# Unread matrix products in six waits at the two ends of a ViT layer

**Profiler page.** How to read it: one execution, slowest core, us unless ns; L and a number is a source line. 1 busy time by engine, 2 the same in 40 slices (tenths; PEclk the granted TensorE clock), 3 DMA queues, 4 the chain that set the end, 5 groups by cost and what they waited for, 6 DMA issues and landing times.

```text
span 1414.3 us, 39864 instructions
## 1 busy us (share of the span) xinstructions
PE 1276.2 (90%) x15492; PEld 865.5 (61%) x15492; DVE 1028.6 (73%) x1740; ACT 717.6 (51%) x2795; POOL 213.6 (15%) x436
## 2 busy tenths in 40 slices
PE   2588445899999999999999999999999999999975
PEld 2466345666666666666666666666666666666632
DVE  7878775677777777777777777777777777777632
ACT  3343263555555555555555555555555555555510
POOL 1678200111111111111111110001111111100000
PEclk9989867999999999999999999999999999999987
DMA  5379732455555555555555545555555554555321
GB/s 206 76 174 269 190 95 46 91 114 113 113 113 114 113 114 113 114 113 114 113 114 113 113 106 109 113 97 122 99 117 104 115 112 109 104 113 104 77 61 52
DMA packets 339129, 161.22 MB, mean 114 GB/s; under 512 B 303504, under 2 KB 322064, under 8 KB 338976
## 3 DMA queue, kind: packets, MB, share of 16 engines
q1 hardware_dynamic: 338976, 158.84, 51.0%
HBM read 49.75 MB, written 33.55 MB: 59 GB/s over the span
## 4 chain that ended last, share of the span: by engine, by line
PE 81%; DVE 7%; ACT 4%; DMA 3%; SPq 2%; issue 1%; POOL 1%; DVEq 0%; ACTq 0%; POOLq 0%
PE ps L543 49%; PE ps L556 24%; PE ps L574 3%; PE ps L591 3%; ACT arena L827 2%; PE ps L491 2%; SPq L364 2%; DMA h_rows<-arena 1%; DVE scales L972 1%; DMA arena<-arena 1%; DVE wo_s L1108 1%; ACT wqkv_s L721 1%; DVE scales L1290 0%; POOL arena L875 0%; DMA arena<-in_x 0%
## 5 line engine op out<-in xcount | busy, mean ns | idle before, releaser
L827 ACT ACTIVATE arena<-arena 128x64 f32<-128x64 f32 x1024 | 339.9, 333 | 45.6 <-DVE arena L1215 45.6
L556 PE MATMUL ps<-arena,wqkv_s 128*128 128x128 f16 x6144 | 357.7, 220 | 0.0
L556 PEld LDWEIGHTS ps<-arena,wqkv_s 128*128 128x128 f16 x6144 | 352.0, 99 | 0.6
L543 PE MATMUL ps<-wo_s,arena 128*128 128x512 f16 x1536 | 339.0, 381 | 3.4 <-DVE arena L1087 3.3
L543 PEld LDWEIGHTS ps<-wo_s,arena 128*128 128x128 f16 x1536 | 150.2, 98 | 187.6 <-issue 8.3
L893 POOL TENSOR_SCALAR arena<-arena 128x1 f32<-128x1 f32 x64 | 37.3, 583 | 1050.4 <-DVE arena L1168 844.1
L827 ACT ACTIVATION_READ_ACCUMULATOR arena<-arena 128x1 f32 x1024 | 191.9, 187 | 0.0
L543 PE MATMUL ps<-wb_s,arena 128*128 128x512 f16 x768 | 175.2, 386 | 11.0 <-DMA arena<-arena 11.0
L543 PE MATMUL ps<-wa_s,arena 128*128 128x512 f16 x768 | 177.6, 382 | 0.0
L747 ACT ACTIVATE arena<-ps 128x512 f16<-128x512 f32 x128 | 76.4, 597 | 198.4 <-PE ps L556 180.0
L1087 DVE TENSOR_TENSOR arena<-ps,arena 128x512 f16<-128x512 f32 x128 | 85.2, 686 | 109.2 <-ACT arena L747 109.2
(11 more groups left out here) (152 smaller groups left out, 1389.1 us busy)
## 6 DMA issues: line engine op xcount, KB each, us to landing
arena<-h_rows SPq DMA_DIRECT2D x64, 512.0 KB, 4.3
h_rows<-arena SPq DMA_DIRECT2D x64, 256.0 KB, 4.3
out_rows<-arena SPq DMA_DIRECT2D x32, 512.0 KB, 3.5
stage<-in_L_attn_Wqkv SPq DMA_DIRECT2D x1, 4352.0 KB, 13.5
stage<-in_L_attn_Wo SPq DMA_DIRECT2D x8, 512.0 KB, 5.7
arena<-in_x SPq DMA_DIRECT2D x16, 128.0 KB, 4.4
wb_s<-in_L_ffn_A_w SPq DMA_DIRECT2D x1, 2048.0 KB, 18.2
stage<-in_L_ffn_B_w SPq DMA_DIRECT2D x1, 2048.0 KB, 8.6
```

Source lines behind the costliest of these rows:

```text
L543: mm = pe.matmul(dst, xt[:, s, k, :], w[:, ws, k, cols], start=(k == 0 and n == 0), stop=(k == ktiles - 1 and n == 2))
L556: mm = pe.matmul(bank[BANK_OF[user]][:, (m % 4) * P:(m % 4 + 1) * P], wqkv_s[:, ws, k, m * P:(m + 1) * P], x1T[:, s, k, :], start=(k == 0 ...
L827: ins = act.activation(v, v, ACT.Exp, bias=nmax[:, h:h + 1], accum_out=ssum[:, h:h + 1])
```

**Timings so far.**

| What | Value |
|---|---|
| Median of three runs | 1419.34 us |
| Profiled execution, its span | 1416.1 us, 1414.3 us |
| Busy: TensorE, VectorE, ScalarE | 1276.2 us (90%), 1028.6 us (73%), 717.6 us (51%) |
| Mean granted TensorE clock | 0.966 |
| Granted clock, 1340-1345, 1345-1350, 1350-1355, 1355-1360 us | 1.00, 0.91, 0.50, 0.91 |
| Granted clock, 1370-1375, 1375-1380, 1380-1385, 1385-1390, 1390-1395 us | 0.80, 0.52, 1.00, 0.67, 0.65 |
| Granted clock, 165-170, 170-175, 175-180, 180-185 us | 0.50, 0.50, 0.50, 0.82 |
| Granted clock, 240-250 us, with idle stretches of 1.88 and 1.85 us in it | 1.00 |
| Chain of waits in the drain: the last three transposes of activations | 3.04, 4.39 and 3.03 us |
| First key/value product, step 0: start, and idle time before it | 176.14 us, 15.87 us |
| Split of the activations for it on ScalarE (x1_hi): end | 170.15 us |
| 96 query products at the full clock (chain, 301.69 us) | 5.36 us |
| 24 products with wa_s of step 32 (1364.63 us) | 5.34 us |

**Task.**

```python
h = tok(A_abslog, A_phase, x, 1024)              # 64 x 64 x 1024
h = h + attn(layernorm(h), Wqkv, Wo)             # 32 heads of 32, shared key and value, alibi, causal
h = h + ffn(layernorm(h), A_w, B_w, Wq_w, keys)  # top 16 of 64 experts of rank 8
return h

def ffn(x, A_w, B_w, Wq_w, keys):
    scores = (x @ Wq_w.T) @ keys.T
    top_vals, top_idx = top_k(scores, 16)
    gate = scatter(softmax(top_vals), top_idx)
    z = (x @ A_w.T).reshape(..., 64, 8) * gate[..., None]
    return z.reshape(..., 512) @ B_w.T * 2
```

**Modification.** A helper, `stay_busy(to, n)`, issues n products of 128 x 128 by 128 x 512 float16 from a weight that is already in SBUF into a PSUM bank. No instruction reads what they write, and each starts its bank anew. It is called before the wait for x1T in steps 0 and 1 (14 products, once the high part of x1 is made), between the two halves of the attention in step 32 (12), before the wait for x2T in step 33 (24), and before the wait for zT in steps 32 and 33 (20 each).

```diff
+            def stay_busy(to, n):
+                for _ in range(n):
+                    pe.matmul(bank[to], wqkv_s[:, 0, 0, 0:P], wqkv_s[:, 0, 0, 0:HALF], start=True, stop=True)
...
                 if on("attn"):
+                    if isinstance(i, int) and i in (0, 1):
+                        pe.wait_ge(x1_hi, i + 1)
+                        stay_busy("wide0", 14)
                     wait(pe, x1_turned, 16 * (i + 1))
                     take_bank(pe, "kv", i)
...
                 if last:
                     attend(i, 0, odd)
+                    emptied(pe, "s_0", i - 1)
+                    stay_busy("sc0", 12)
                     attend(i, 1, odd)
                     project(i)
+                if isinstance(i, int) and i == LAST:
+                    stay_busy("sc0", 24)
                 if on("ffn"):
                     wait(pe, x2_turned, 16 * (i - 1))
...
             def tail(i, odd, on):
                 if on("proj") and not (isinstance(i, int) and i == TILES):
                     project(i)
+                if isinstance(i, int) and i >= TILES:
+                    stay_busy("sc0", 20)
                 if on("ffn"):
                     wait(pe, z_turned, 16 * (i - 1))
```

**After the run.** The kernel now needs 0.79% less time.

The changed kernel took 1402.48 us (median of nine runs, 1396.74 to 1406.71); the kernel before, run beside it and counted with its first three, 1413.97 us (median of nine, 1410.06 to 1419.52). The ratio is 0.9921, 95% interval 0.9899 to 0.9942: faster by 0.8%. The predicted time of 1410 us lies 7.5 us above, and the low end of the range, 1403 us, half a microsecond above.

The account below looks back on a forecast made before the run. The prediction took one serial chain of product, split, DMA transpose and next product to bound the kernel in the drain. Drain 8.8 us and fill 1.4 us, about 10 us saved, led to 1410 us, range 1403 to 1415.

Parts of the forecast that it names:

- forecast of the drain: Drain: long products behind waits get back 2.3, 2.15, 1.35 and 2.1 us, short ones about 0.9; 8.8 us in all.
- feared weak term: Projection of step 32: if the clock falls in about 0.6 and 1.4 us of idle time, 2.3 us are lost.
- term of the fill: Queries of step 0, on the chain: 6.79 us against 5.36 at the full clock, so 1.4 us may come back.
- step 1's own fillers: Fill, step 1: nothing gained, as TensorE waits 10.47 us for VectorE behind the keys and the clock falls again.

**Why the mechanism was right and the time too high.**

**Main cause.** The change saves 9.2 us in the drain because TensorE's granted clock no longer falls to 0.50 (1.2 GHz) in the waits for DMA transposes: from the second feed-forward product of step 31 to the end it is 74.9 us before and 65.7 us after. Before, TensorE idled 5.5 to 6.5 us in three of these waits and 3.2 us in a fourth, and the real product behind each ran its first part at the low level; the granted clock in the five-microsecond stretches there was 0.50 to 0.91. After, it is 1.00 throughout. The Trainium skill describes this in "TensorE: Matmul & The Clock Gate", section "HAM oscillation — how this bites in real kernels": in a kernel with thin matrices, a wait for a DMA between batches of products lets the gate fall, and the next batch starts slow, every time. The trace of the kernel before agrees: four waits of 3.2 to 6.5 us, and behind each a first product of 1.15, 7.49, 1.46 and 7.42 us that takes 0.85, 5.35, 0.87 and 5.35 us at the full clock. Behind waits of 2.5 to 2.75 us other executions show both, slow products and fast ones (last section).

**The forecast of the drain, 8.8 us, held term by term.** The projection of step 32 went from 12.82 to 10.53 us, the second feed-forward product of step 32 from 7.49 to 5.35, router and first feed-forward product of step 33 together from 7.97 to 6.07 on the chain, the last product from 7.42 to 5.35, the short attention half (the second of step 32) from 1.15 to 0.85: 8.7 us. The rest of the 9.2 us is a transpose of the attention weights that landed about 0.5 us sooner (4.73 to 4.25 us). In two versions without unread products in that wait it took 4.26 and 4.25 us too, and 4.48 us in one with them, so it is not their doing. The size of a term also moves from one execution to another: with only the fill's first wait filled, and none of the drain's, the four long products took 13.31, 7.74, 6.81 and 7.48 us, and the drain 75.1 us.

**It is the filled wait, not a product in front of it.** With two unread products in each of the six waits, semaphores and order as in the change, the kernel took 1413.32 us against 1413.23 before (ratio 0.9982, interval 0.9957 to 1.0007), and the four long products were at 12.20, 7.04, 6.60 and 7.37 us. With the drain's four waits filled and the fill left as it was, it took 1405.64 us (ratio 0.9935, interval 0.9896 to 0.9975), and the drain lasted 65.9 us against 65.7 with all six filled and 74.9 before.

**The feared weak term held.** The forecast doubted the projection of step 32, because about 0.6 us of idle time before the short attention half and 1.42 us behind it remain. The clock stayed at 1.00 through them; the 0.6 us were not there in this execution, because the transpose landed sooner, and with only the drain filled 0.28 us remained and the projection took 10.53 us too. With the wait between the attention halves alone left empty the projection took 12.15 us and the drain 1.7 us more, while the later products stayed at 5.35 us.

**The term of the fill, 1.4 us, was right in its place and is open in the sum.** The queries of step 0 did go from 6.79 to 5.37 us on the chain. From the first split of activations to the first projection it was 80.6 us before and 79.4 us after, so 1.2 us of the gain arrived. But with only the drain filled, and these queries at 6.83 us, it was 79.2 us, no longer than with the fill's products. There the clock had not fallen behind a 2.51 us wait in step 1: one group took 1.31 us instead of 1.97, the next 2.84 instead of 3.58. It fell in all three executions with step 0 filled and in one of three without, so whether filling step 0 makes step 1 slower is not shown. With step 0's products alone the kernel took 1412.41 us against 1413.23 (ratio 0.9985, interval 0.9956 to 1.0014), which neither shows 1.4 us nor excludes them. The forecast followed the saved 1.4 us only to the next wait. For step 1's own fillers it said nothing would be gained; that held: the clock was down again (0.51 from 205 to 210 us) when the keys' product came 8.91 us after them.

**The step that put the time outside the range is its base.** The forecast subtracted about 10 us from 1419.34 us, the middle of three runs that lay at 1412.71, 1419.34 and 1419.52, as if the rest of the kernel always took the same time. Nine runs of the same kernel have a median of 1413.97 us, 20 others 1413.23, from 1407.2 to 1419.37. The base was 5.4 us too high; the other 2.1 of the 7.5 us between 1410 and 1402.48 are the saving, 11.5 us between the medians instead of about 10, and the rounding. From 1413.97 the same subtraction gives 1404 us, and the range moved down by 5.4 us, 1397.6 to 1409.6, holds the measured time. The three runs gave a warning: 1412.71 less 10 is already below the range's low end.

What moves the base is, at least in part, the granted clock in a stage that the forecast left out. In the convolution, which no version changes, eight products behind the same 2.50 us wait took 3.68 us in the execution profiled before and 2.00 us in that of the version with step 0's products alone, where the clock stayed at 1.00 from 60 to 110 us. This group and three later ones lost 4.8 us on the chain of waits, and the product that ends the stage started at 153.46 and at 148.41 us. In the execution of the changed kernel the group was slow too (3.55 us), so the two profiles can be compared. The stretch from the first projection to the drain, by contrast, differs by only 1.0 us between the six profiled executions (1088.7 to 1089.8 us). Of the 20 later runs the three below 1408 us had a mean granted clock of 0.973 or 0.974, the six above 1418 us one of 0.966. That the convolution makes the whole spread is not shown, because the other runs have no trace.

**What stays open.** The nine runs differ in the median by 11.5 us, the two profiled spans by 10.2. Both are inside the ratio's interval, 8 to 14 us, so whether the fill adds anything beside the drain's 9.2 us is not settled; one execution of each version is too few for about a microsecond. Why the clock in the convolution fell in five of six executions and not in the sixth is open too.

**What to carry to other kernels.**

Where a serial chain alternates products and DMA waits like those here (2.75 to 6.5 us), compare each product behind a wait with the same shape in the steady state: the difference is what the clock costs, term by term, and unread products that nearly fill the wait give it back. Size them from the wait's row so that they end before the data, here by about a microsecond; two products per wait gained nothing that ten runs could tell, and whether a saving ahead of another long wait arrives has to be looked up behind that one. Before subtracting a saving, look at how far the runs of the unchanged kernel lie apart: here that spread, 12 us, was as large as the saving. And where the saving is the clock's, look for other waits in which the clock can fall in one execution and not in the next, because they move the base.

**What was not expected of the hardware.**

The length of one idle stretch did not decide whether the clock fell. TensorE waited the same 2.51 us for VectorE in step 1 of all six profiled executions; behind it the same eight transposes took 1.97 us in four of them and 1.31 us in two. In these two the granted clock was 1.00 from 230 to 248 us, in the changed kernel 0.80 from 234 to 237 and 0.72 from 237 to 241 us. Behind the 2.50 us wait in the convolution the products were slow in five of the six (3.54 to 3.68 us, against 2.00). And after a 2.75 us wait the clock held through the 0.85 us product that followed, and was down under the next one, which came after another 1.42 us of idle time (0.99, then 0.58). What decides it beyond the wait's length is not settled here.
